# Gate and up projections of five tiles by seven block products for eight, with their weight combinations made on chip, and all transposes on TensorE

### Which function is being tuned?

```python
qkv = x @ W_qkv
# rotary embedding, scores over this window of 128 and the one before it, softmax, values
x = _layernorm(x + attn @ W_out)
wg, wu, wd = w_gate / 127, w_up / 127, w_down / 127
gate = jnp.einsum('bsd,hd->bsh', x, wg)
up = jnp.einsum('bsd,hd->bsh', x, wu)
h = jax.nn.silu(gate) * up
x = _layernorm(x + jnp.einsum('bsh,dh->bsd', h, wd))
```

### What does the change do?

In tiles 2 to 6, two chunks of hidden units (a pair), the two halves of the 1024 inputs and the two halves of the 512 tokens form a 2x2 block product, which `part` does with seven products instead of eight (Winograd's form of Strassen's scheme), for gate and up side by side. A product is 8 matmuls of 128x128 weights by 256 columns; 12 pairs give 84 products per tile. ScalarE and VectorE combine the seven results (`part_out`, `part_add`) and VectorE the inputs (`y_form`). The seven weight combinations of a pair are made by VectorE in tiles 0 and 1 (`sum_w`) and written to HBM as float16 (`store_forms`); tiles 2 to 6 read them as 42 blocks of 512 KB per tile into seven buffers, of which four lie over the output projection's weights `wo`, which are loaded anew for each of tiles 2 to 7. All transposes of y and of the attention output are made on TensorE and copied out by ScalarE. `AFTER` places the next tile's query, key and value products among the 84.

```diff
+STRASSEN = range(2, NT - 1)
+NPR = HC // 2
+
+
+def _entries():
+
+    out = []
+    for r in range(NPR // 2):
+        a, b, late = 2 * r, 2 * r + 1, 2 * r - 1
+        out += [(a, 2), (a, 1)]
+        out += [(late, 6), (late, 7), (a, 6), (late, 5), (a, 7), (late, 4), (a, 5), (late, 3)] if r else [(a, 6), (a, 7), (a, 5)]
+        out += [(a, 4), (b, 2), (a, 3), (b, 1)]
+    return out + [(NPR - 1, m) for m in (6, 7, 5, 4, 3)]
+
+
+ENTRIES = _entries()
+ENTRY_OF = {pm: e for e, pm in enumerate(ENTRIES)}
+NLOAD = len(ENTRIES) // 2
+HOMES = 7
+
+LANE_BANK = [{1: 0, 6: 0, 5: 0, 3: 0, 2: 1, 7: 2, 4: 2}, {1: 3, 6: 3, 5: 3, 3: 3, 2: 4, 7: 5, 4: 5}]
+
+AFTER = {1: [5, 6], 3: [7], 78: [21], 80: [22], 82: [23]}
+AFTER.update({9 + 14 * r + at: [8 + 3 * r + n] for r in range(3) for n, at in enumerate((1, 4, 12))})
+AFTER.update({9 + 14 * (3 + r) + at: [17 + 2 * r + n] for r in range(2) for n, at in enumerate((1, 12))})
+
+FORM_SEQ = [0, 1, 2, 3, 4, 5, 11, 6, 7, 8, 9, 10]
+FORM_NTH = {0: 1, 2: 2, 4: 3, 6: 4, 8: 5, 10: 6, 1: 1, 3: 2, 5: 3, 11: 4, 7: 5, 9: 6}
+HALF_FORMS = {0: {0: [(0, 1)], 22: [(11, 0)], 23: [(11, 1)]}, 1: {}}
+for _j in range(1, 6):
+    HALF_FORMS[0][2 * _j - 1] = [(_j, 0)]
+    HALF_FORMS[0][2 * _j] = [(_j, 1)]
+for _j, _hc in ((6, 9), (7, 11), (8, 13), (9, 16), (10, 18)):
+    HALF_FORMS[1][_hc] = [(_j, 0)]
+    HALF_FORMS[1][_hc + 1] = [(_j, 1)]
+STORE_AT = {0: {1: 0, 3: 1, 5: 2, 7: 3, 9: 4, 11: 5, 23: 11}, 1: {11: 6, 13: 7, 15: 8, 18: 9, 20: 10}}
...
+        home = [gu[i].ap() for i in range(3)] + [wo[:, i * 2048:(i + 1) * 2048] for i in range(4)]
+
+        part_buf = {1: xt[0].ap().bitcast(F32), 7: xt[1].ap().bitcast(F32)}
+        u2_buf = [r2[0][:, i * 512:(i + 1) * 512] for i in range(2)]
+        lane_bf = [work.ap().bitcast(BF16)[:, 2048 * i:2048 * i + 2048] for i in range(2)]
+        blocks = [lane_bf[i][:, 0:1536].rearrange("p (b s n) -> p b s n", b=3, s=2) for i in range(2)]
+        a_last = [lane_bf[i][:, 1536:1792] for i in range(2)]
+        r2_16 = r2[1].ap().bitcast(F16)
+        four_of = lambda ap: ap.rearrange("p (c n) -> p c n", c=4)
+        y_of = {1: y_fm.ap().rearrange("p (c n) -> p c n", c=DC)[:, 0:4, 0:256],
+                2: y_fm.ap().rearrange("p (c n) -> p c n", c=DC)[:, 4:8, 0:256],
+                3: y_fm.ap().rearrange("p (c n) -> p c n", c=DC)[:, 4:8, 256:512],
+                5: four_of(r2_16[:, 0:1024]), 6: four_of(r2_16[:, 1024:2048]),
+                7: y_fm.ap().rearrange("p (c n) -> p c n", c=DC)[:, 0:4, 256:512], 4: four_of(r1.ap())}
+
+        sum_buf = [[r2[0].ap().bitcast(F16)[:, 0:1024], r2[0].ap().bitcast(F16)[:, 1024:2048],
+                    r2_16[:, 0:1024], r2_16[:, 1024:2048]],
+                   [xt[0].ap(), xt[1].ap(), r1.ap(), attn_fm]]
...
+            def part(t, x):
+
+                j, m = ENTRIES[x]
+                n, dst = pair_no(t, j), bank(LANE_BANK[j % 2][m])
+                if m == 2:
+                    if x == 0:
+                        e.wait_ge(G["ty_ev"], ty_count(t, 1))
+                    if j >= 2:
+                        e.wait_ge(G["c11"], n - 1)
+                    elif j == 0:
+                        e.wait_ge(G["qk_ev"], 16 * (t + 1) + 2)
+                    else:
+                        e.wait_ge(G["v_ev"], 8 * (t + 1) + 2)
+                elif m == 1:
+                    if j >= 2:
+                        e.wait_ge(G["h"], HC * t + 2 * (j - 2) + 1)
+                    elif j == 0:
+                        e.wait_ge(G["qk_ev"], 16 * (t + 1) + 1)
+                    else:
+                        e.wait_ge(G["v_ev"], 8 * (t + 1) + 1)
+                elif m == 6:
+                    if j == 0:
+                        e.wait_ge(G["ty"], 8 * (t - 1))
+                    e.wait_ge(G["p1"], n + 1)
+                elif m == 7:
+                    if j >= 2:
+                        e.wait_ge(G["c21"], n - 1)
+                    elif j == 0:
+                        e.wait_ge(G["qk_ev"], 16 * (t + 1) + 3)
+                    else:
+                        e.wait_ge(G["ty_ev"], ty_count(t))
+                elif m == 5:
+                    e.wait_ge(G["u2"], n + 1)
+                elif m == 4:
+                    e.wait_ge(G["p7"], n + 1)
+                else:
+                    e.wait_ge(G["c22"], n + 1)
+                wt, loaded, count = load_of(t, x // 2)
+                if x % 2 == 0:
+                    e.wait_ge(loaded, count)
+                for half in range(2):
+                    for c in range(4):
+                        w0 = x % 2 * 1024 + half * 512 + c * 128
+                        mm = e.matmul(out=dst[:, half * 256:half * 256 + 256], lhsT=wt[:, w0:w0 + 128],
+                                      rhs=y_of[m][:, c, :], start=(m in (1, 2, 7) and half == 0 and c == 0),
+                                      stop=(c == 3), skip_group_check=True)
+                mm.then_inc(PART_MM[m], 1)
...
                 qkv(t + 1, ORDER[0])
                 transp(t, 3)
+                y_transp(t, 1)
                 qkv(t + 1, ORDER[1])
                 outp(t, 3)
-                for k in range(2, 5):
+                qkv(t + 1, ORDER[2])
+                y_transp(t, 2)
+                for k in range(3, 5):
                     qkv(t + 1, ORDER[k])
                 y_transp(t, 3)
+                if t in STRASSEN:
+                    for x in range(len(ENTRIES)):
+                        part(t, x)
+                        for k in AFTER.get(x, []):
+                            qkv(t + 1, ORDER[k])
+                    continue
...
+            def part_out(t, x):
+
+                j, m = ENTRIES[x]
+                n, src = pair_no(t, j), bank(LANE_BANK[j % 2][m])
+                if m == 1:
+                    e.wait_ge(G["x1_mm"], n + 1)
+                    if n:
+                        e.wait_ge(G["c11"], n)
+                    e.copy(out=part_buf[1], in_=src).then_inc(G["p1"], 1)
+                elif m == 7:
+                    e.wait_ge(G["z7_mm"], n + 1)
+                    if n:
+                        e.wait_ge(G["c22"], n)
+                    e.copy(out=part_buf[7], in_=src).then_inc(G["p7"], 1)
+                elif m == 6:
+                    e.wait_ge(G["x6_mm"], n + 1)
+                    if j == 0:
+                        e.wait_ge(out_st[0], 64 + 32 * (t - 2))
+                    if n >= 2:
+                        e.wait_ge(G["c21"], n - 1)
+                    e.copy(out=u2_buf[j % 2], in_=src).then_inc(G["u2"], 1)
+                elif m == 3:
+                    e.wait_ge(G["x3_mm"], n + 1)
+                    e.activation(out=a_last[j % 2], in_=src[:, 0:256], func=AF.Silu,
+                                 scale=consts[:, 1:2]).then_inc(G["a_last"], 1)
+
+            def silu_rest(t, j):
+
+                n = pair_no(t, j)
+                e.wait_ge(G["c21"], n + 1)
+                e.activation(out=blocks[j % 2][:, :, 0, :], in_=blocks[j % 2][:, :, 0, :], func=AF.Silu,
+                             scale=consts[:, 1:2]).then_inc(G["a_rest"], 1)
...
+            def y_form(t, q):
+
+                k, cols = 8 * (t - 2) + 4 * q, slice(128 * q, 128 * q + 128)
+                if q == 0:
+                    e.wait_ge(G["ty_ev"], ty_count(t, 2))
+                    e.wait_ge(out_st[1], 48 + 16 * (t - 2))
+                    e.wait_ge(G["y"], 4 * t + 4)
+                else:
+                    e.wait_ge(G["ty_ev"], ty_count(t))
+                e.tensor_tensor(out=y_of[5][:, :, cols], in0=y_of[7][:, :, cols], in1=y_of[1][:, :, cols],
+                                op=ALU.subtract).then_inc(G["ty"], 1)
+                e.wait_ge(G["ty"], k + 1)
+                e.tensor_tensor(out=y_of[7][:, :, cols], in0=y_of[3][:, :, cols], in1=y_of[7][:, :, cols],
+                                op=ALU.subtract).then_inc(G["ty"], 1)
+                e.tensor_tensor(out=y_of[6][:, :, cols], in0=y_of[3][:, :, cols], in1=y_of[5][:, :, cols],
+                                op=ALU.subtract).then_inc(G["ty"], 1)
+                e.wait_ge(G["ty"], k + 3)
+                e.tensor_tensor(out=y_of[4][:, :, cols], in0=y_of[2][:, :, cols], in1=y_of[6][:, :, cols],
+                                op=ALU.subtract).then_inc(G["ty"], 1)
+
+            def part_add(t, x):
+
+                j, m = ENTRIES[x]
+                n, src, lane = pair_no(t, j), bank(LANE_BANK[j % 2][m]), j % 2
+                halves = lambda ap: ap.rearrange("p (s n) -> p s n", s=2)
+                if m == 1:
+                    e.wait_ge(G["p1"], n + 1)
+                    if n >= 2:
+                        e.wait_ge(G["h"], HC * t + 2 * (j - 2) + 2 if j >= 2 else HC * t)
+                    e.tensor_tensor(out=blocks[lane][:, 2], in0=halves(bank(LANE_BANK[lane][2])), in1=halves(part_buf[1]),
+                                    op=ALU.add).then_inc(G["c11"], 1)
+                elif m == 5:
+                    e.wait_ge(G["p7"], n + 1)
+                    e.wait_ge(G["x5_mm"], n + 1)
```

(181 more changed lines are left out.)

251 lines of the change are left out of this document (153 added, 98 removed), and 2 rows, old and new, of the table names.

### What does the profiler show before the change?

One profiled execution on the slowest core, in us unless ns is written; L12 is line 12 of the kernel. 1 busy time (PEld: TensorE's weight loads), 2 busy tenths in 40 slices (PEclk: granted clock), 3 DMA queues, 4 the chain that ended last, 5 costly groups with the idle time before them and its releaser, 6 DMA issues.

```text
span 1550.5 us, 24967 instructions; the slowest of 8 cores (1538.6 to 1550.5 us)
## 1 busy us (share of the span) xinstructions
PE 1505.2 (97%) x8868; PEld 715.7 (46%) x8868; DVE 735.3 (47%) x1252; ACT 480.0 (31%) x699; POOL 272.9 (18%) x506
## 2 busy tenths in 40 slices
PE   6999999999999999999999999999999999998998
PEld 2444444444454444544444444544444444445443
DVE  0763136563484324843258332773327733275325
ACT  1642232322343223332233322433224322233210
POOL 7002121011211112112121111211112111211100
PEclk9999999999999999999999999999999999999999
DMA  9999999599788987989878897898968889597951
GB/s 149 202 198 173 149 185 168 90 173 156 166 207 148 174 149 183 202 146 168 151 213 169 156 175 138 241 133 167 174 135 231 150 162 171 124 240 133 178 149 55
DMA packets 120249, 257.08 MB, mean 166 GB/s; under 512 B 36416, under 2 KB 44736, under 8 KB 120128
## 3 DMA queue, kind: packets, MB, share of 16 engines
q0 software_dynamic: 78176, 213.94, 74.8%
q1 hardware_dynamic: 41952, 41.54, 10.5%
HBM read 368.68 MB, written 21.50 MB: 252 GB/s over the span
## 4 chain that ended last, share of the span: by engine, by line
PE 87%; DMA 7%; issue 2%; DVE 2%; ACT 1%; POOL 0%; DVEq 0%; SPq 0%; POOLq 0%; ACTq 0%
PE sc L700 42%; PE dn L564 12%; PE dn L648 7%; PE pvb L432 6%; PE dn L432 5%; DMA gu<-wform_d 3%; PE dn L439 3%; PE pvb L439 2%; PE sc L432 2%; PE dn L521 2%; PE pvb L501 1%; PE sc L480 1%; DMA wv<-wv_d 1%; DMA xt<-x_tm 1%; DMA attn_fm<-attn_tm 1%
## 5 line engine op out<-in xcount | busy, mean ns | idle before, releaser
L700 PE MATMUL sc<-y_fm,gu 128*128 128x512 f16 (+1 forms) x2656 | 585.8, 376 | 0.2 <-DMA gu<-wgu_d 0.2
L700 PEld LDWEIGHTS sc<-y_fm,gu 128*128 128x128 bf16 x2656 | 258.5, 98 | 308.6 <-issue 0.7
L1265 DVE TENSOR_TENSOR h_sb<-pt,sc 128x512 bf16<-128x512 bf16 x190 | 130.6, 687 | 554.6 <-PE sc L700 530.0
L923 ACT ACTIVATE pt<-sc,consts 128x512 bf16<-128x512 f32 x190 | 130.4, 687 | 319.6 <-PE sc L700 319.5
L1526 POOL DMA_DIRECT2D gu<-wgu_d x165 | 87.4, 530 | 598.0 <-PE sc L700 509.0
L878 ACT ACTIVATE pt<-sc,consts 128x1024 f16<-128x1024 f32 x112 | 129.6, 1200 | 198.5 <-PE sc L480 198.4
L564 PE MATMUL dn<-wd,h_sb 128*128 128x512 bf16 x576 | 133.3, 379 | 1.3 <-DVE r L1197 1.3
L648 PE MATMUL dn<-wo,attn_fm 128*128 128x512 f16 x496 | 114.9, 383 | 6.3 <-DMA attn_fm<-attn_tm 2.4
L1049 DVE TENSOR_TENSOR pt<-pt,mask 128x1024 f16<-128x1024 f16 x112 | 75.5, 688 | 28.6 <-ACT pt L878 28.4
L1509 POOL DMA_DIRECT2D qk_all<-wqk_d x96 | 52.4, 548 | 190.2 <-PE sc L432 97.2
L564 PEld LDWEIGHTS dn<-wd,h_sb 128*128 128x128 bf16 x576 | 53.9, 98 | 63.4 <-issue 2.2
(11 more groups left out here) (241 smaller groups left out, 1611.9 us busy)
## 6 DMA issues: line engine op xcount, KB each, us to landing
gu<-wgu_d POOLq DMA_DIRECT2D x165, 512.0 KB, 7.0
gu<-wform_d POOLq DMA_DIRECT2D x57, 512.0 KB, 5.9
qk_all<-wqk_d POOLq DMA_DIRECT2D x96, 256.0 KB, 7.2
turn<-turn SPq DMA_DIRECT2D x224, 64.0 KB, 5.5
out_tm<-r SPq DMA_DIRECT2D x24, 512.0 KB, 3.3
x<-wform_d POOLq DMA_DIRECT2D x24, 512.0 KB, 8.2
xt<-x_tm POOLq DMA_DIRECT2D x30, 256.0 KB, 9.6
x<-x_fm POOLq DMA_DIRECT2D x14, 512.0 KB, 10.4
```

The source lines that it names most:

```text
L700: mm = e.matmul(out=bank(b0 + part)[:, w0 * 128:w1 * 128], lhsT=wt[:, part * 1024 + dc * 128:part * 1024 + (dc + 1) * 128], rhs=y_fm[:, dc ...
L923: e.activation(out=a_sb[hc % 2], in_=bank(gu_bank(t, hc)), func=AF.Silu, scale=consts[:, 1:2]).then_inc(G["silu"], 1)
L1265: e.tensor_tensor(out=h_sb[:, hc * TILE:(hc + 1) * TILE], in0=a_sb[hc % 2], in1=bank(gu_bank(t, hc) + 1), op=ALU.mult).then_inc(G["h"], 1)
```

### What were the times without the change?

| | |
|---|---|
| time, median of 3 runs | 1551.14 us (1550.56 to 1551.67) |
| profiled execution, span of its slowest core | 1550.5 us (cores: 1538.6 to 1550.5) |
| TensorE matmul busy | 1505.2 us (97%), 8868 matmuls |
| VectorE busy | 735.3 us (47%) |
| ScalarE busy | 480.0 us (31%) |
| GpSimd busy | 272.9 us (18%) |
| DMA, software queue | 213.94 MB, 74.8% of 16 engines' span |
| DMA, hardware queues of the program | 41.54 MB, 10.5% |
| HBM read, written | 368.68 MB, 21.50 MB |
| chain that ended last | TensorE 87%, DMA 7%, issue 2%, VectorE 2% |

### What happened to the run time?

Change in run time: +6.5%.

| | before | after |
|---|---|---|
| time, median | 1550.64 us (1549.16 to 1551.67) | 1663.18 us (1642.36 to 1715.59) |
| ratio after to before | | 1.065, 95% interval 1.058 to 1.072 |
| profiled execution, slowest core | 1550.5 us | 1640.8 us |
| its cores | 1538.6 to 1550.5 us | 1611.8 to 1640.8 us |
| mean granted TensorE clock, cores | 0.996 to 0.998 | 0.965 to 0.976 |

What follows compares the result with a forecast made beforehand. TensorE was taken to bound the kernel: 47.5 us saved by the products against 13.4 us of transposes, net about -34 us, gave 1517 us. Some 6 us of waits made it 1523 us, range 1507 to 1548 us.

Steps and rivals of the forecast that it cites:

- The gain of the products: Gate-and-up stages, tiles 2 to 6: 672 matmuls of 256 columns replace 384 of 512, saving 9.5 us a tile, 47.5 over five.
- Transposes: 22 windows of y or attention output, 8 TensorE transposes each at 0.076 us, add 13.4 us.
- The stream of combined blocks: Gate-and-up stages: 42 uncast blocks a tile (22.0 MB) cost 76 us of DMA; the stage's 100 us just fits.
- strongest way to slower: Combined blocks arrive at 172 GB/s: stage 152 us against 116, kernel some 1730 us; slower by over 0.2% in all 0.10.
- The reload: Attention stages: loading wo again adds 12 us of DMA to each; waits at wo fall within some 6 us overall.
- The stores: Tiles 0 and 1 must store 22 MB; waits there fall within some 6 us; mild form, 10 us lost a tile, about 1570.
- all waits together: Over the run, some 6 us added at the stores, at wo and at the chains between product, ScalarE copy and VectorE sum.

### Why was the prediction wrong?

The prediction forecast 1523 us, a gain of 28; the kernel took 1663.18 us in the median against 1550.64, a ratio of 1.065, and 1640.8 against 1550.5 us in the profiled executions. **The main cause is DMA work that the new scheme brings beside its products, at times when the DMA engines are full and somebody waits for the data or for a buffer.** With the reload of the output projection's weights left out, which is forced by laying gate-and-up buffers over them, the kernel took 1585.3 us: 71 us less by the ratios (0.046), 59 us by the profiled executions. With the stores of the weight combinations in tiles 0 and 1 left out it took 1613.7 us: 45 us less by the ratios (0.029), 29 us by the profiled executions. With both left out it takes 1548.5 us, 0.4% below the one before.

- **The gain of the products: right.** It put 672 matmuls of 256 columns at 0.109 us each in place of 384 of 512 at 0.216. The timeline after shows eight every 0.873 us, which is 0.109 us each. The 9.5 us per tile are there, in TensorE's work.
- **Transposes: right in kind, a little high.** It took 13.4 us for 22 windows; a window takes 0.45 us in the timeline after, so 9.9 us.
- **The stream of combined blocks: right.** It said that 42 blocks per tile, read without a cast, would just fit. They did: the waits list of TensorE after has no entry for them, and DMA moved 288 GB/s in that stage against 172 before. Its strongest way to slower, combined blocks at the cast rate, didn't happen; the loss came from elsewhere. (Its price for that, 1730 us, set the stage at 116 us before, with 19 products of the next tile; before, the stage holds 17 and takes 112.3 us, so the sum should have given some 1750.)
- **The reload: the step that failed.** It counted 12 us of DMA for the reload per attention stage and then charged next to nothing for it, although its own row, the first part of such a stage, showed a DMA share of 1.03. There was no room to hide it there. In tile 3 the blocks issued behind the reload landed after 21.5 us, TensorE waited 9.25 us, and the twelve matmuls behind the pause took 5.16 us instead of 2.75, at half clock. Attention stages of tiles 3 to 6 grew to 82.2 us on average (cores 0 to 3), against 75.4 before and 73.2 with no reload. It wasn't the stage's whole DMA work that was too much: in tile 3 the mean share of the stage was 0.94 before, when it still had DMA transposes, and 0.80 with the reload, and behind the first 40 us it was 0.54 to 0.87. The reload had to pass in the 30 us at a share of 1.01 to 1.06. Issued behind the three blocks that the next product wants it won 0.016 only, as the wait moved to the output projection, which wants the reloaded weights soon after (36.6 us on the slowest core).
- **What in the reload costs:** with the same eight transfers read as 16 bits, without a cast, the attention stages took 75.3 us, as with half of the casting transfers. The loss lies mostly in the float32 reads or their cast; the two were not told apart. All of these transfers stood in GpSimd's queue. The Trainium skill, "DMA: Bandwidth & Descriptors", section SWDGE vs HWDGE vs iDMA, ties casts in a transfer to that path; the profile agrees in that every casting load is listed under POOLq.
- **The stores: the other failed step.** It named 22 MB of stores as a risk and gave all waits together 6 us. It looked at bytes, not at who waits for them to land. VectorE waited 10.68 and 15.78 us to reuse a buffer whose store had not landed, with its next product for h, which TensorE waits for, behind it in its order; GpSimd waited up to 10.91 us before loads that TensorE needed. Tile 0's gate-and-up stage went from 104.1 to 148.0 us, and to 113.4 with the stores left out and all sums kept. The same bytes spread with more buffers, so that nobody waits, weren't tried.
- **The rest of the gap to the forecast.** Even with both left out the kernel is 25 us above 1523. On its slowest core 9.7 us are in tile 0's gate-and-up stage (113.8 for 104.1 us), with 7.8 us of waits for its weight blocks. More is in the stages of seven products. By its matmuls such a stage should take 112.3 - 9.5 + 3.45 (two products moved in from the attention stage, 1.73 us each) = 106.2 us. It takes about 109.5 in the changed kernel, and with both left out 110.2 to 113.6 us on the slowest core, 29 us too much over the five; the attention stages and the transposes give part of that back. TensorE waits at the head of each stage, 15.4 us in the five (10.1 in the changed kernel), for a ScalarE copy whose buffer is freed by the landing of an output row, and 4.4 us for h; behind the pauses in tiles 2 and 3 the granted clock was 0.83 over 10 us and 0.74 over 13 us. The prediction had 6 us for all waits of the run. The chain that ended last shows the output row ahead of the copy, here in the changed kernel:

```profile
743.54 6.87 DMA out_tm<-r
750.54 0.60 ACT r L1116
751.38 1.91 PE sc L851 x16
```

No run keeps the output projection's weights in place and streams the combined blocks into fewer buffers, so whether the gain of the products can be had that way stays open.

### What carries over to other kernels?

Before crediting a scheme that does less arithmetic, list what it makes somebody load again or store once. Hold each transfer against the DMA share of the stretch between the moment its buffer comes free and the moment its data is wanted, and not against the mean of the stage: here 9.5 us per tile of real TensorE gain met a reload of 2.1 MB that had to pass in a stretch with a share of 1.01 to 1.06, in a stage with a mean of 0.80, and it took 59 to 71 us in six stages. Price a transfer that casts from float32 above one of the same size in SBUF that doesn't; here eight of the first kind cost 9.0 us per stage and eight of the second 2.1. For every store whose source is reused, ask which engine waits for it to land and what else stands behind that wait in the engine's order.

### What did the hardware show unexpectedly?

- A wait on TensorE cost more than its own length: behind the pause of 9.25 us in tile 3 twelve matmuls took 5.16 us instead of 2.75. Over the run the mean granted clock fell from 0.996 or more to 0.965 to 0.976, and rose back to 0.988 to 0.995 with reload and stores left out.
- The cores of one run spread more with the change: 1611.8 to 1640.8 us, against 1538.6 to 1550.5 before. Cores 1, 3, 5 and 7 wait 37.5 to 39.2 us for the down-projection blocks, cores 0, 2, 4 and 6 wait 56.2 to 60.2 us. It goes by pairs: in each of the five executions of the changed kernel one core of each pair 0 and 1, 2 and 3, 4 and 5, 6 and 7 took 18.5 to 34.6 us longer than the other, and which of the two changed from one execution to the next. With reload and stores left out the difference within a pair is 5.8 to 13.4 us. The Trainium skill, "HBM Reference", section Specifications (TRN2), says that two cores share the bandwidth of one memory domain; the pairs fit that, and no run here shows whether it makes this spread.
